# Turning the attention values with VectorE and eight DMA pieces in place of TensorE, and splitting the two key operations across a batch boundary

## The edit

The latents' turn is no longer done by four TensorE transposes and one copy (ACT at a boundary, DVE at the start). DVE turns them in 32 x 32 blocks from `k_rope[64:128]` into `lat[64:128]`, and SyncE's queue then puts the blocks in their place with eight DMAs of 16 KB (runs of 128 bytes), at a boundary between the regroup of pair 6 and that of pair 7. DVE's two operations on the new keys part: the first (`key`) goes ahead of a turn in the step of pair 6, the second (`key_added`) moves behind the first block of the step of pair 7.

```diff
+            def values_moved(V):
+                sp.wait_ge(v_turned, V.b1)
+                for j in range(2):
+                    blocks = lat[RANK + 32 * j:RANK + 32 * j + 32].rearrange("p (k i c) -> p i k c", k=TT, i=4)
+                    for i in range(4):
+                        sp.dma_start(v_next[32 * i:32 * i + 32, :, 32 * j:32 * j + 32], blocks[:, i]).then_inc(v_next_set, 16)
...
             sp.wait_ge(wq_lo_set, 3)
+            values_moved(Item(sp, 0, 0))
             regroup(Item(sp, 0, 0))
...
-                for p in range(6, PAIRS):
-                    regroup(Item(sp, b, p))
+                regroup(Item(sp, b, 6))
+                values_moved(Item(sp, nb, 0))
+                regroup(Item(sp, b, 7))
                 regroup(Item(sp, nb, 0))
...
-            def values_turned(dst, V):
-
-                for k in range(TT):
-                    mm = pe.transpose(dst[:, k * P:(k + 1) * P], k_rope[:, k * P:(k + 1) * P], ident[:])
-                mm.then_inc(v_turned, 1)
...
-                            if Q.pair == 1:
-                                pe.wait_ge(v_next_set, Q.b1)
...
-                        if values is not None:
-
-                            pe.wait_ge(q_evac[1], values.n2)
-                            pe.wait_ge(k_full, values.b1)
-                            values_turned(q_bank, values)
...
-            def values_out(V):
-                act.wait_ge(v_turned, V.b1)
-                act.copy(v_next[:], q_bank[:].rearrange("p (k r) -> p k r", k=TT)[:, :, ROPE:P]).then_inc(v_next_set, 1)
-
             def values_in(T):
-                act.wait_ge(v_next_set, T.b1)
+                act.wait_ge(v_next_set, T.count("moved values", T.b * 128 + 128))
                 act.wait_ge(pv, T.after(3))
                 act.copy(v_lat[:], v_next[:]).then_inc(v_set, 1)
...
                 dve.scalar_tensor_tensor(out=k_rope[:], in0=src[:], scalar=b_a[:, 1:2], in1=rope[:, 0],
                                          op0=ALU.add, op1=ALU.mult).then_inc(k_read, 1)
+
+            def key_added(L):
                 dve.wait_ge(k_read, dve.snap(2 * L.b + 2))
                 dve.tensor_tensor(k_rope[0:ROPE], k_rope[0:ROPE], lat[0:ROPE], ALU.add).then_inc(k_full, 1)
...
+            def values_cut(V):
+                dve.wait_ge(k_full, V.b1)
+                dve.wait_ge(cq_hi_set, V.b1)
+                dve.wait_ge(cq_set, V.b1)
+                dve.transpose(lat[RANK:P], k_rope[ROPE:P]).then_inc(v_turned, 1)
...
                             turn_block(R, 3)
                             inverse(R, U is None and R.pair == 0)
+                        if values is not None:
+                            key_added(values)
...
                     else:
+                        if k == 3 and latents is not None:
+                            key(latents, q_bank)
                         turn_block(S, k - 1, O is None and S.pair < 2)
...
-                        if latents is not None:
-                            key(latents, q_bank)
+                        if values is not None:
+                            values_cut(values)
```

More of the change, by code:

```diff
@@ L585, in step @@
                         if k == 2:
-                            if S.pair == 0:
-                                pe.wait_ge(v_next_set, 1)
                             bias_half(S.pair)
@@ L608, in _ @@
             pe.wait_ge(k_loaded, 16 * 3)
-            pe.wait_ge(k_full, 1)
-            values_turned(u_bank, first)
             def turn(b, at=2):
@@ L892, in step @@
                     if k == 3:
-                        if values is not None:
-                            values_out(values)
                         if Q is not None:
@@ L1153, in _ @@
             key(first, bank[3])
+            key_added(first)
             query_turned(first)
@@ L1158, in _ @@
             weights_low(2, 1, 4)
-            values_out(u_bank, first)
+            values_cut(first)
             dve.wait_ge(small_loaded, 16 * 6)
```

## The program it belongs to

```python
q = (x @ wq_a_w + wq_a_b) @ wq_b_w + wq_b_b            # rank 64 in between
ckv = x @ wkv_a_w + wkv_a_b
compressed_kv, k_pe = ckv[..., :64], ckv[..., 64:]      # 64 latents, 64 rotary
kv = (compressed_kv @ wkv_b_w + wkv_b_b).reshape(bs, seq_len, 16, 128 + 128)
k_pe = apply_rope(k_pe)                                 # one key part for all heads
scores = einsum('bqhd,bkhd->bhqk', qf, kf) / sqrt(128)
out = einsum('bhqk,bkhd->bqhd', softmax(scores), v)
x = layernorm(x + out.reshape(...) @ wo_w + wo_b)
x = layernorm(x + experts(x))                           # 8 units of 128, 6 of them routed
```

## Where the time went without the edit

| what | before |
|---|---|
| median of three executions | 1235.71 us |
| the profiled execution, its own time | 1232.11 us |
| span of the profiled execution | 1230.2 us |
| PE busy | 1155.5 us (94%) |
| DVE busy | 969.2 us (79%) |
| ACT busy | 743.6 us (60%) |
| queue 1 (SyncE's DMAs), share of 16 engines | 54.7% |
| queue 10 (ScalarE's DMAs): packets, share | 45632, 8.1% |
| a DMA of `regroup`, issue to landing, median | 3.7 us |
| PE's wait for regrouped probabilities (`arena<-arena`) before L492 | 19.0 us, 8 times |
| DVE's wait for the same DMAs before L1061 | 12.1 us, 7 times |

### Profiler output for the unedited kernel

The page is one execution under the profiler, slowest core; times in us unless marked ns, Lnnn a source line. Parts: engine busy times, 40 slices in busy tenths (PEclk is TensorE's granted clock), DMA queues, the critical chain, the costliest instruction groups (busy, mean ns, idle before and its releaser), DMA issues.

```text
span 1230.2 us, 18996 instructions
## 1 busy us (share of the span) xinstructions
PE 1155.5 (94%) x5680; PEld 786.8 (64%) x5680; DVE 969.2 (79%) x1304; ACT 743.6 (60%) x1671; POOL 753.4 (61%) x568
## 2 busy tenths in 40 slices
PE   6899999999999999999999999999859999999995
PEld 4655565665556556655655665565537888888884
DVE  3687889889888988988898898889826766677764
ACT  3666667666667766676676667667724454544451
POOL 2666676766767676776767677676804534444443
PEclk9999999999999999999999999999969999999998
DMA  8378778688887878888787888878860111111011
GB/s 334 90 187 196 178 188 214 172 196 200 206 195 186 211 173 198 198 206 197 187 210 174 199 197 206 195 173 210 216 170 18 52 51 51 34 51 51 17 35 35
DMA packets 109119, 192.36 MB, mean 156 GB/s; under 512 B 30104, under 2 KB 67744, under 8 KB 108576
## 3 DMA queue, kind: packets, MB, share of 16 engines
q1 hardware_dynamic: 63456, 168.45, 54.7%
q10 hardware_dynamic: 45632, 23.55, 8.1%
HBM read 44.06 MB, written 9.44 MB: 43 GB/s over the span
## 4 chain that ended last, share of the span: by engine, by line
POOL 32%; PE 27%; issue 18%; DVE 7%; ACT 6%; SPq 5%; DMA 3%; ACTq 1%; POOLq 1%; DVEq 0%
POOL q_lo L1343 7%; POOL roped L1359 5%; POOL roped L1361 5%; POOL roped L1351 4%; POOL roped L1349 4%; SPq L339 4%; PE s_bank L642 4%; PE s_bank L643 4%; PE s_bank L644 4%; POOL u_lo L1338 3%; DVE arena L1061 3%; PE u_bank L492 3%; PE z_bank L659 1%; PE z_bank L661 1%; PE z_bank L660 1%
## 5 line engine op out<-in xcount | busy, mean ns | idle before, releaser
L862 ACT ACTIVATE arena<-s_bank,neg_max 128x512 f32<-128x512 f32 x512 | 347.0, 684 | 118.7 <-DVE neg_max L1114 113.9
L1114 DVE TENSOR_REDUCE neg_max<-s_bank 128x2 f32<-128x1024 f32 x256 | 307.9, 1203 | 59.5 <-PE s_bank L532 59.3
L1061 DVE STREAM_TRANSPOSE arena<-arena 128x1024 f32<-128x1024 f32 x256 | 316.0, 1234 | 21.8 <-DMA arena<-arena 12.1
L1343 POOL TENSOR_TENSOR q_lo<-roped,q_hi 128x512 fp32r<-128x512 f32 x128 | 169.6, 1325 | 187.5 <-ACT q_hi L795 187.5
L492 PE MATMUL u_bank<-arena,v_lat 128*64 128x512 f32 x1024 | 250.5, 611 | 19.3 <-DMA arena<-arena 19.0
L530 PE MATMUL s_bank<-k_split,q_hi 128*128 128x512 f32 x512 | 215.5, 421 | 10.5 <-POOL q_lo L1343 4.7
L532 PE MATMUL s_bank<-k_split,q_lo 128*128 128x512 f32 x512 | 201.1, 393 | 0.0
L531 PE MATMUL s_bank<-k_split,q_hi 128*128 128x512 f32 x512 | 200.5, 392 | 0.0
L1409 POOL TENSOR_TENSOR u_lo<-arena,u_hi 128x512 fp32r<-128x512 f32 x64 | 87.5, 1369 | 166.1 <-ACT u_hi L947 166.1
L492 PEld LDWEIGHTS u_bank<-arena,v_lat 128*64 128x64 f32 x1024 | 62.9, 137 | 141.2 <-issue 114.7
L530 PEld LDWEIGHTS s_bank<-k_split,q_hi 128*128 128x128 f32 x512 | 96.0, 188 | 84.5 <-POOL q_lo L1343 41.1
(11 more groups left out here) (154 smaller groups left out, 2179.8 us busy)
## 6 DMA issues: line engine op xcount, KB each, us to landing
arena<-arena SPq DMA_DIRECT2D x1024, 128.0 KB, 3.7
inv_b<-inv_scratch ACTq DMA_DIRECT2D x126, 128.0 KB, 4.1
x_t<-in_xT SPq DMA_DIRECT2D x8, 512.0 KB, 4.2
x_b<-in_x SPq DMA_DIRECT2D x8, 512.0 KB, 4.0
k_split<-k_split ACTq DMA_DIRECT2D x16, 256.0 KB, 6.3
x_scratch<-z SPq DMA_DIRECT2D x8, 512.0 KB, 3.6
x_t<-x_scratch SPq DMA_DIRECT2D x8, 512.0 KB, 4.2
x_b<-x_scratch SPq DMA_DIRECT2D x8, 512.0 KB, 3.2
```

What stands on the lines that cost most here:

```text
L862: e = act.activation(probs[:, k % 2, m * SEQ:(m + 1) * SEQ], s_bank[k % 2][:, m], ACT.Exp, bias=neg_max[:, S.buf, j:j + 1], accum_out=sums ...
L1061: dve.transpose(rows[:, k // 2, 8 * (k % 2):8 * (k % 2) + 8], probs[:, k % 2].rearrange("p (a g c) -> p a g c", a=8, g=4)).then_inc(turned ...
L1114: dve.tensor_reduce(neg_max[:, S.buf, 2 * k:2 * k + 2], s_bank[k % 2][:], AX.X, ALU.max, negate=True).then_inc(rowmax[k], 1)
L1343: pool.tensor_tensor(q_lo[:, Q.buf, h], roped[:, h], q_hi[:, Q.buf, h].bitcast(F32), ALU.subtract)\
```

## Forecast, written ahead of the run

The prediction took SyncE's DMA queue to bound the kernel at the seven batch boundaries. Earlier regroup 6 against eight extra issues netted likeliest 0.3 us gained per boundary, 2 us in all: 1233.5 us, range 1226 to 1243.

## Measured

Slower: a run takes 1.0% more time than it did.

The changed kernel took 1247.85 us (median of six executions, 1244.51 to 1252.25), the kernel before 1235.45 us on the same chip (six executions): a ratio of 1.0104, 95% interval 1.0080 to 1.0129. It is slower by 12.4 us.

The account below looks back on a forecast made before the run.

Parts of the forecast that it names:

- the kernel stands on SyncE's queue at each boundary: At the seven batch boundaries: TensorE, and DVE's turn with it, wait 1.72 us for pair 6's probabilities.
- the regroup of pair 6 comes 0.6 us sooner: At each boundary: key addition after pair 6's last turn, so its regroup starts and lands about 0.6 us earlier; 4 us in all.
- the eight issues take 5.1 us: On SyncE's queue at each boundary: eight more issues at 0.64 us each, 5.1 us, set against the gain.
- the regroup of pair 7 begins 1 to 2 us late: At each boundary: value issues last until 790.6 to 791.6, while regroup 7 could begin at 789.5; 1 to 2 us late.
- the sum had 0 to 1 us: Pair 7's regroup at a boundary: lands at 804.5 to 805.5 against a need moved to 804.5, 0 to 1 us late.
- 0.3 us of gain was likeliest: Net at each boundary: 0.6 us gained to 0.4 us lost, likeliest 0.3 us gained, 2 us in all.
- the cost lies at the boundaries alone: Whole kernel: gains and losses were counted at the seven batch boundaries only, with no term for the start.
- the key addition costs 0.68 us wherever it stands: DVE at each boundary: the key's addition, 0.68 us, moves behind pair 6's last turn, with no longer time forecast there.
- taking TensorE's transposes out is swallowed by the wait behind them: TensorE at each boundary: transposes of about 0.4 us precede the wait for pair 6, so removing them gains nothing.
- DVE's turn of the values: DVE at each boundary: the new 64 x 512 turn, about 0.65 us, fits into 1.10 us of idle time before 785.73.
- the next regroup, of the next batch's pair 0, finds the queue free: After regroup 7 at each boundary: the next regroup, ready near 803.5, finds the queue free, so nothing adds up over steps.
- The strongest way to slower: At each boundary: small pieces issue or move slower, regroup 7 over 2 us late, 1.2 us net lost each; 1244 us.

## Afterwards

### Why the prediction was wrong

The main cause of the slowdown is the eight extra DMA issues on SyncE's queue. They hold it for 5.2 us at each of seven batch boundaries, in front of the regroup of pair 7 (the sixteen DMAs that put this pair's turned probabilities in place for TensorE), whose data is ready 4.0 us before its first issue. With one issue instead of eight at each boundary the kernel took 1235.34 us instead of 1247.85: 12.5 us, or 1.8 us a boundary. With eight issues of 1/32 of the size it took 1246.09 us, so it is the issues and not the bytes. From one boundary to the next the traces agree: 109.0 us with eight issues, 107.2 us with one. The same eight issues stand in front of the first regroup at the start; with them issued earlier there the kernel took 1243.68 us, 4.2 us less by medians whose intervals overlap, and the traces put the loss at the start at 6.4 us. Moving the keys' operations gives 5.5 us by itself (1229.08 against a median of 1234.6 us in the same comparison). Minus 5.5, plus 12.5, plus 4 to 6 is plus 11 to 13 us, against the 12.4 us measured.

Point by point:

- That the kernel stands on SyncE's queue at each boundary, and that the regroup of pair 6 comes 0.6 us sooner by the later key addition. Held. It started 0.7 us sooner, TensorE's wait for it went from 1.72 to 0.18 us, and the keys' part alone is worth 5.5 us where 4 us were forecast.
- That the eight issues take 5.1 us at 0.64 us each. Held: 5.24 us.
- That the regroup of pair 7 begins 1 to 2 us late. This is the step that failed. It begins 4.6 us later than before against the same reference, 4.0 us after its own turn. The term was mis-sized because sixteen issues were taken at 10.2 us from a regroup in a quieter stretch. At the boundary they last longer in both kernels: 11.7 us before (776.95 to 788.67) and 12.55 us after. Two issues of 1.28 and 1.39 us stand in that stretch before, and three of 1.00, 1.27 and 1.75 us after, around and just behind the time at which ScalarE's queue issues its two key swaps of 256 KB; that one causes the other is argued, not shown. So regroup 6 filled the queue until 808.14 us, 1.4 us before the next turn's end at 809.54, and nearly all of the 5.2 us came on top. With the landing then late, TensorE waits 2.11 us for pair 7, where the sum had 0 to 1 us against a need 0.6 us sooner. Counted over a whole batch, the boundary lost 1.0 us (109.0 against 108.1 us), where 0.3 us of gain was likeliest.
- That the cost lies at the boundaries alone. The start was left out of the sum, a second step that failed. There DVE had turned the values by 27.5 us, but their issue was written behind the wait for the query weights, which ends at 47.64 us, and the first regroup stands behind that wait too. The regroup began 5.3 us later, the first product waited 5.09 us, and TensorE then ran the product in 3.47 instead of 1.94 us at a lower granted clock (mean 0.79 from 68 to 75 us). This is a loss of 4.2 us by the medians and 6.4 us by the traces.
- That the key addition costs 0.68 us wherever it stands. It takes 1.81 us in its new place, beside a GpSimd operation. That was missed, but it is not the cause of the loss: with the keys moved alone it is as long, and that kernel is the fastest of all; with the keys put back and the pieces kept, the time stayed at 1250.28 us. It may still eat into the gain of moving the keys: there TensorE's waits fell by 9.5 us and the kernel by 5.5.
- That taking TensorE's transposes out is swallowed by the wait behind them, and that DVE's turn of the values, 0.71 us, fits where it idled. For the first the traces speak: from one boundary to the next it is 107.1 us with the transposes (only the keys moved) and 107.2 us without (one piece at each boundary); no run takes them out alone. The second held only in part: with the longer key addition DVE has no idle time left there, and its turn of pair 7 ends 0.7 us later than before against the same reference.
- That the next regroup, of the next batch's pair 0, finds the queue free. Missed: its turn ended at 822.42 us, and the queue came free only at 823.85. No wait of TensorE followed from it at this boundary.
- The strongest way to slower that the prediction gave named the right place: the regroup of pair 7 over 2 us late and 1.2 us lost at each boundary, 1244 us. That is near the 1.0 us lost; the start makes the rest. It gave slow small pieces as the reason. The pieces were as slow to issue as forecast; the room in front of them was smaller.

### What to carry to other kernels

A queue that issues DMAs is an engine with its own busy time: here 0.6 us each, nearly alike for 0.5, 16 and 128 KB. Count issues, not bytes, and measure the queue's free time in the very stretch where new ones go. Where the data of a new transfer is ready long before it is needed, its place on an in-order queue is set by what stands behind it, and the first pass through the loop needs its own look.

### What the runs showed of the hardware that was not expected

- The issue of a DMA on SyncE's queue took 567 ns with 4 runs of 128 bytes and 602 ns with 128 runs. Single issues of the regroup took up to 2.1 us somewhere in the kernel before, and up to 1.75 us at the boundary shown of the changed kernel.
- A DVE addition of 64 x 512 with both inputs in SBUF took 1.80 us instead of 0.68 us when GpSimd's 1.28 us operation started 0.02 us ahead of it, seven times of seven in the changed kernel.
- After 5.1 us in which TensorE hardly worked, eight matmuls took 3.68 us instead of 1.94 us, with a granted clock of 0.62 over the next 7 us. A shorter wait can be paid for again too: behind one of 1.89 us at 497 us the product took 3.60 us at a granted clock of 0.54, while behind the five others of 1.25 to 2.13 us at the boundaries it took 1.94 us. Which of the two follows, no run tells.
- What stays open: in the profiled execution the first boundary's wait for pair 7 was 5.11 us, the later ones 1.25 to 2.13 us. The regroup began 27.7 us after the first key operation there (26.8 us at the boundary above) and landed 14.1 us after its first issue (12.2 us). The other kernels with eight issues at each boundary waited 2.4 to 3.0 us at their first one. No run tells why this one was longer.
